# Audio tower on one core: where the next expert tile is turned, and which engines do the middle taps and the skip addition

## What was changed

On TensorE the turn of tile s+1 moves from behind the first products of tile s to a place ahead of them, and no longer waits for that tile's weights; VectorE copies the turned rows ahead of its other work on tile s. In the gated layer the middle tap of all six convolutions moves from VectorE (tensor_scalar) to ScalarE (Identity with scale and bias), behind the Silus of both sequences. The addition of the inner skip moves to GpSimd, which adds the two skips together early; VectorE's last addition then adds that sum.

```diff
@@ gpsimd, gated layer
-                for _ in range(10):
+                for _ in range(5):
+                    yield
+                for l in lanes:
+                    pool.wait_ge(sem("n1_out"), n1(g, l))
+                    nc.gpsimd.tensor_tensor(g_buf(l, "h"), g_buf(l, "h"), g_buf(l, "xl"), ALU.add).then_inc(sem("residual"), 1)
+                for _ in range(5):
                     yield
@@ tensor, experts
                     if there(s, n_tiles):
+                        pe.wait_ge(sem("xt_kept"), base + s + 1)
+                    if there(s + 1, n_tiles):
+                        turn_in(s + 1, (k + 1) % 8)
+                    if there(s, n_tiles):
                         pe.wait_ge(sem("w_kept"), base + s + 1)
-                        pe.wait_ge(sem("xt_kept"), base + s + 1)
...
-                    if there(s + 1, n_tiles):
-                        turn_in(s + 1, (k + 1) % 8)
@@ scalar, gated layer, each of five chunks
+                    for l in lanes:
+                        act.wait_ge(sem("silu"), k1(g, l, c, 5))
+                        to = g_buf(l, "uv")[:, c * TP:c * TP + T] if c < 4 else g_buf(l, "z")
+                        go(to, g_buf(l, f"hs{c % 2}")[:, 1:T + 1], ACT.Identity, bias=vec(gat, CG, "cb", c),
+                           scale=fold[:, 6 + c:7 + c]).then_inc(sem("conv1"), 1)
@@ scalar, gated layer, output convolution
+                for l in lanes:
+                    act.wait_ge(sem("out_silu"), 2 * n1(g, l) - l % 2 - 1)
+                    go(g_buf(l, "z"), g_buf(l, "hs0")[:, 1:T + 1], ACT.Identity, bias=vec(gat, CG, "cb", 5),
+                       scale=fold[:, 11:12]).then_inc(sem("out_silu"), 1)
@@ vector, gated layer
-                        dve.wait_ge(sem("silu"), k1(g, l, c, 5))
-                        ts(dst(l), hs(l)[:, 1:T + 1], fold[:, 6 + c:7 + c], vec(gat, CG, "cb", c), ALU.mult, ALU.add)\
-                            .then_inc(sem("conv12"), 1)
...
+                        dve.wait_ge(sem("conv1"), k1(g, l, c, 5))
+                        stt(dst(l), hs(l)[:, 0:T], taps(l, c)[0], dst(l), ALU.mult, ALU.add).then_inc(sem("conv2"), 1)
...
-                    ts(g_buf(l, "z"), g_buf(l, "hs0")[:, 1:T + 1], fold[:, 11:12], vec(gat, CG, "cb", 5),
-                       ALU.mult, ALU.add).then_inc(sem("out_conv"), 1)
...
-                    tt(g_buf(l, "z"), g_buf(l, "z"), g_buf(l, "xl"), ALU.add).then_inc(sem("out_conv"), 1)
                 for l in lanes:
-                    dve.wait_ge(sem("out_conv"), k1(g, l, 3, 4))
+                    dve.wait_ge(sem("out_conv"), k1(g, l, 1, 2))
+                    dve.wait_ge(sem("residual"), n1(g, l))
                     tt(h3[:, g * L1 + l, 0:T], g_buf(l, "z"), g_buf(l, "h"), ALU.add).then_inc(sem("h_done"), 1)
@@ vector, experts
+                    if there(s + 1, n_tiles):
+                        dve.wait_ge(sem("x_turned"), base + s + 2)
+                        nc.vector.tensor_copy(xt[:, (k + 1) % 4, :], ps[6][:, 0:P]).then_inc(sem("xt_kept"), 1)
                     if there(s, n_tiles) and stage == 0:
...
-                    if there(s + 1, n_tiles):
-                        dve.wait_ge(sem("x_turned"), base + s + 2)
-                        nc.vector.tensor_copy(xt[:, (k + 1) % 4, :], ps[6][:, 0:P]).then_inc(sem("xt_kept"), 1)
```

More of the change, by code:

```diff
@@ L1678, in stage @@
                     for l in lanes:
-                        dve.wait_ge(sem("silu"), k1(g, l, c, 5))
-                        ts(dst(l), hs(l)[:, 1:T + 1], fold[:, 6 + c:7 + c], vec(gat, CG, "cb", c), ALU.mult, ALU.add)\
-                            .then_inc(sem("conv12"), 1)
+                        dve.wait_ge(sem("conv1"), k1(g, l, c, 5))
+                        stt(dst(l), hs(l)[:, 0:T], taps(l, c)[0], dst(l), ALU.mult, ALU.add).then_inc(sem("conv2"), 1)
                     for l in lanes:
[L1683 to L1686, removed]
+                        dve.wait_ge(sem("conv2"), k1(g, l, c, 5))
                         stt(dst(l), hs(l)[:, 2:T + 2], taps(l, c)[1], dst(l), ALU.mult, ALU.add).then_inc(sem("conv3"), 1)
@@ L1743, in stage @@
                 for l in lanes:
-                    dve.wait_ge(sem("out_silu"), n1(g, l))
-                    ts(g_buf(l, "z"), g_buf(l, "hs0")[:, 1:T + 1], fold[:, 11:12], vec(gat, CG, "cb", 5),
-                       ALU.mult, ALU.add).then_inc(sem("out_conv"), 1)
-                for l in lanes:
-                    dve.wait_ge(sem("out_conv"), k1(g, l, 0, 4))
+                    dve.wait_ge(sem("out_silu"), 2 * n1(g, l) - l % 2 + 1)
                     stt(g_buf(l, "z"), g_buf(l, "hs0")[:, 0:T], taps(l, 5)[0], g_buf(l, "z"), ALU.mult, ALU.add)\
@@ L1751, in stage @@
                 for l in lanes:
-                    dve.wait_ge(sem("out_conv"), k1(g, l, 1, 4))
+                    dve.wait_ge(sem("out_conv"), k1(g, l, 0, 2))
                     stt(g_buf(l, "z"), g_buf(l, "hs0")[:, 2:T + 2], taps(l, 5)[1], g_buf(l, "z"), ALU.mult, ALU.add)\
                         .then_inc(sem("out_conv"), 1)
-                for l in lanes:
-                    dve.wait_ge(sem("out_conv"), k1(g, l, 2, 4))
-                    tt(g_buf(l, "z"), g_buf(l, "z"), g_buf(l, "xl"), ALU.add).then_inc(sem("out_conv"), 1)
                 dve.wait_ge(sem("zeroed"), 64)
                 for l in lanes:
-                    dve.wait_ge(sem("out_conv"), k1(g, l, 3, 4))
+                    dve.wait_ge(sem("out_conv"), k1(g, l, 1, 2))
+                    dve.wait_ge(sem("residual"), n1(g, l))
                     tt(h3[:, g * L1 + l, 0:T], g_buf(l, "z"), g_buf(l, "h"), ALU.add).then_inc(sem("h_done"), 1)
```

## The program it belongs to

```python
def _conv_module(x, ln_g, ln_b, w, b, cw, cb):          # gated layer: u, v, qk and out
    xn = layernorm(x) * ln_g + ln_b
    h = silu(xn @ w + b)
    hp = pad(h, 1 frame on each side)
    conv = hp[:, :-2] * cw[:, 0] + hp[:, 1:-1] * cw[:, 1] + hp[:, 2:] * cw[:, 2] + cb
    return h + conv
...
    return _conv_module(gated, out_...) + x              # skip inside the layer
...
h = h + gated_layer(layernorm(h))                        # skip around it
# expert layers, per token with its chosen expert e (first layer one expert, second layer two):
y = gelu(x @ W1[e] + b1[e]) @ W2[e] + b2[e]              # first
y = (silu(x @ W[e]) * (x @ V[e])) @ W2[e]                # second
```

## The kernel as it stood

| what | value |
|---|---|
| median of 3 runs (lowest to highest) | 1393.8 us (1392.89 to 1394.4) |
| profiled execution, its span | 1391.77 us, 1389.8 us |
| busy, share of the span | PE 84%, PEld 59%, DVE 57%, ACT 47%, POOL 21% |
| gated layer, 14 to 280 us, busy us of 266 | PE 218.26, DVE 187.70, ACT 129.44, POOL 39.42 |
| cosine products on GpSimd (L603) during the first pair's end | six from 105.74 us, 7.34 us in all |
| first expert layer, 618 to 634 us, busy us of 16 | PE 14.94, DVE 7.80, ACT 8.82 |
| second expert layer, 1200 to 1280 us, busy us of 80 | PE 80.00, PEld 80.00, DVE 33.45, ACT 47.15 |

### Profiler output for the unedited kernel

How to read it: one execution, slowest core, us unless ns; L and a number is a source line. 1 busy time by engine, 2 the same in 40 slices (tenths; PEclk the granted TensorE clock), 3 DMA queues, 4 the chain that set the end, 5 groups by cost and what they waited for, 6 DMA issues and landing times.

```text
span 1389.8 us, 33123 instructions
## 1 busy us (share of the span) xinstructions
PE 1171.0 (84%) x13172; PEld 813.1 (59%) x13173; DVE 791.5 (57%) x1627; ACT 653.5 (47%) x1079; POOL 294.1 (21%) x329
## 2 busy tenths in 40 slices
PE   6697987879999998878688899978899885999982
PEld 3454544545555555767355555545555554999981
DVE  3786868565666642535556566466756644444445
ACT  3454544434555445544334545444444543555540
POOL 1202112002121240141511212011222413304206
PEclk9899999889999987989689999989999996999995
DMA  7000000031000000121500000000001001212212
GB/s 271 18 1 1 0 1 0 1 120 18 2 2 2 2 22 25 47 84 47 204 3 20 2 20 20 1 19 2 19 14 32 15 11 44 71 45 72 64 38 90
DMA packets 42030, 51.02 MB, mean 37 GB/s; under 512 B 8464, under 2 KB 36112, under 8 KB 40624
## 3 DMA queue, kind: packets, MB, share of 16 engines
q1 hardware_dynamic: 37296, 39.77, 8.7%
q0 software_dynamic: 4608, 9.45, 2.3%
HBM read 31.93 MB, written 17.27 MB: 35 GB/s over the span
## 4 chain that ended last, share of the span: by engine, by line
PE 65%; DVE 17%; ACT 7%; issue 5%; POOL 4%; DMA 2%; DVEq 0%; ACTq 0%; SPq 0%; POOLq 0%
PE ps L713 35%; PE ps L1070 6%; PE ps L1243 3%; PE ps L1122 3%; DVE big L2119 2%; POOL big L637 2%; PE ps L791 2%; PE ps L781 2%; ACT big L1281 2%; PE ps L1240 2%; PE ps L987 2%; PE ps L984 2%; PE ps L970 1%; PE ps L998 1%; DVE big L2140 1%
## 5 line engine op out<-in xcount | busy, mean ns | idle before, releaser
L713 PE MATMUL ps<-big 16*64 16x64 f32 (+6 forms) x5616 | 328.0, 286 | 38.6 <-ACT big L1436 12.3
L713 PEld LDWEIGHTS ps<-big 16*64 16x64 f32 (+4 forms) x5616 | 271.6, 160 | 108.2 <-issue 48.5
L713 PE MATMUL ps<-big,cst 128*128 128x376 f32 (+3 forms) x400 | 160.7, 526 | 52.1 <-ACT big L1369 21.9
L713 PEld LDWEIGHTS ps<-big,cst 128*128 128x128 f32 x400 | 73.3, 205 | 111.0 <-ACT big L1369 31.2
L1281 ACT ACTIVATE big<-ps 128x744 f32<-128x744 f32 (+1 forms) x96 | 75.6, 788 | 91.0 <-PE ps L713 90.0
L1568 DVE TENSOR_REDUCE big<-ps 128x2 f32<-128x742 f32 (+1 forms) x96 | 88.6, 928 | 49.3 <-PE ps L713 37.1
L1070 PE MATMUL ps<-big 128*128 x832 | 113.0, 279 | 3.2 <-DVE big L1923 1.4
L2119 DVE TENSOR_TENSOR big<-ps,cst 128x768 f32<-128x768 f32 x64 | 58.3, 953 | 97.1 <-PE ps L713 97.1
L713 PE MATMUL ps<-big,lay 128*128 128x376 f32 x256 | 102.4, 537 | 12.9 <-DVE big L2140 7.7
L1436 ACT ACTIVATE big<-big 128x1024 f32 (+1 forms) x104 | 92.7, 892 | 39.6 <-PE ps L713 26.2
L637 POOL DMA_INDIRECT big<-slot_y,slot_no x72 | 68.1, 945 | 194.6 <-DMA slot_y<-big 173.9
(11 more groups left out here) (227 smaller groups left out, 1981.9 us busy)
## 6 DMA issues: line engine op xcount, KB each, us to landing
big<-slot_x SPq DMA_DIRECT2D x26, 256.0 KB
slot_y<-big SPq DMA_DIRECT2D x26, 256.0 KB
lay<-in_lay SPq DMA_DIRECT2D x8, 581.0 KB, 3.8
slot_x<-h_all SPq DMA_DIRECT2D x4, 1024.0 KB, 13.2
big<-in_w SPq DMA_DIRECT2D x2, 2048.0 KB, 10.7
big<-in_xcol SPq DMA_DIRECT2D x8, 289.8 KB
big<-in_wa SPq DMA_DIRECT2D x1, 2048.0 KB, 7.8
big<-in_wb SPq DMA_DIRECT2D x1, 2048.0 KB, 12.2
```

Source lines behind the costliest of these rows:

```text
L713: return mm(out, w, x, start=True, stop=True)
```

## A guess before measuring

Gated layers bound by VectorE only in places, elsewhere by TensorE or GpSimd cosine products; VectorE close to the first expert period, TensorE full in the second. 2 + 1.5 + 1 + 3 = 7.5 us off 1393.8; said 1386.5, range 1379 to 1393.

## On the chip

New time over old: 0.9884, so faster.

The changed kernel takes 1375.91 us (median of 6 runs, 1372.26 to 1381.35) against 1393.91 us (6 runs, 1387.4 to 1395.37) before, 18.0 us less by the medians. The ratio of the times is 0.9884, with a 95% interval of 0.9864 to 0.9904, which is 16.2 us (13.4 to 19.0). The profiled execution took 1372.26 us, the shortest of the six; its span is 19.3 us shorter than that of before. The runs of one kernel differ by 7 to 14 us, and the longer ones have the lower mean granted clock of TensorE: 27 runs of the kernel before go from 1386.24 us at 0.921 to 1398.97 us at 0.913, so a difference of a few microseconds between two single traces need not come from the change.

A forecast was written before the change was run, and what follows sets the result against it.

The forecast's parts named there:

- The sum: Whole kernel: gains of 2 + 1.5 + 1 + 3 = 7.5 us off 1393.8, giving 1386.3 us.
- 2 + 1.5 + 1: Gated layers: 2 us from the first pair's convolutions, 0.5 us net for each middle three, 1 us for the last pair's tail.
- First expert layer: TensorE stands 0.26 us per tile until the next rows' copy ends; the earlier turn removes this wait; counted 3 us.
- the halving: First expert layer: VectorE with register loads is close to the 2.27 us period, so 0.13 us over some 25 tiles.
- Second expert layer: TensorE is busy 80.00 of 80 us there, so nothing is gained.
- First pair's convolutions: Gated layer, five chunks at 2.83 us: VectorE then needs 2.06 per chunk, ScalarE 2.34, giving about 2 us.
- Ends of the pairs: Skip additions (2.53 us for two) leave VectorE, against ScalarE delays: 0.5 us net for each middle three, 1 us for the last.
- 2.4 us of delay per pair: Pair ends: Identities delay the previous logarithm about 1.2 us, and the gamma and GpSimd products by as much.

## Looking back

### Why the prediction was too small

I forecast 1386.5 us, 7.5 us less; the kernel took 1375.9, 18.0 us less. The direction was right, the size was not, and the time lies outside the range of 1379 to 1393.

- **Main cause.** The two moves in the expert layers (TensorE's turn of the next tile's rows and VectorE's copy of them, both ahead of this tile's work) are worth about three times what I forecast for them. The sum has 3 us; in the traces of before and after these layers became 8.5 us shorter, 6.7 in the first and 1.8 in the second, and with these moves alone the kernel took 1382.8 us against 1394.5, 11.7 us less. Most of the rest of the excess goes with TensorE's granted clock, which the sum puts at nothing: the softmax layer, whose code did not change, became 5.4 us shorter in the same traces, with the clock in its end at 0.75 for 0.66.
- **The clock between runs.** The kernel before, unchanged, took 1386.2 us at a mean granted clock of 0.921 and 1399.0 at 0.913. With the gated layer's changes alone the kernel took 1380.8 us, 13.7 us less than before, but its runs also had the higher clock (0.923 on average, for 0.917). A straight line of time against mean clock through all 104 runs, with one offset per kernel, falls 1.1 us for each 0.001 of clock. By this estimate, at equal clock, the expert layers' moves give 10 us, the gated layer's changes 5 (the sum has 2 + 1.5 + 1), and both together 13.5, each to about 1.5 us. So at equal clock the parts nearly add; that they gave 11.7 and 13.7 us singly and only 18.0 together goes mostly with the clock. Why the runs with the gated layer's changes alone had the higher clock is not shown.
- **First expert layer: right mechanism, and this is the step that failed: the halving.** I said that TensorE waits 0.26 us per tile for the copy of the next rows, and then halved the gain because VectorE with its register loads seemed close to the period: 0.13 us on 25 tiles, 3 us. The period fell from 2.27 to 1.98 us, 0.29 us per tile, and the layer was 6.7 us shorter. VectorE's register loads had been waited for inside one chain (products, bias addition, load, copy, products); with the copy fed by a turn made ahead of the products, they run beside the products, and TensorE no longer stands. It takes both moves: with the copy moved alone the kernel took 1396.6 us and with the turn moved alone 1394.2, against 1394.5 before. With one of them the copy still depends on this tile's products, through the turn or through the bias addition.
- **Second expert layer: wrong.** I read TensorE busy 80.00 of 80 us in its middle and counted nothing. The layer became 1.8 us shorter, at its start, where no tile has run ahead yet: before, 0.69 us (1171.06 to 1171.75) of turn and copy stood between the first tile's products and the second's, and TensorE stood another 0.43 ahead of the third's; after, only 0.11 us of turn stands in either place.
- **First pair's convolutions: right.** I forecast 2 us; the period fell from 2.83 to 2.08 us per chunk, and from the first products to ScalarE's first operation behind the convolutions the pair took 13.4 us for 16.1 (27.93 to 41.34, for 26.94 to 43.06), 2.7 us less. ScalarE did not hold it at 2.34 as I had added up from the durations of single operations: its operations overlap, and two Silus and two Identities start again after 2.08 us (31.70 to 33.78).
- **Ends of the pairs: the net was too large.** I forecast 0.5 us for each of three pairs and 1 for the last, 2.5 in all, from the skip additions gone against 2.4 us of delay per pair by the middle taps, which are Identity operations on ScalarE now. From TensorE's first product (13.60 us before, 14.29 after) to the start of the last addition the gated layer became 3.3 us shorter, 2.7 of which are the first pair's convolutions, so about 0.6 us is left for the ends. With the skip additions alone moved to GpSimd the gated layer ended 7.2 us earlier (293.2 for 300.4) and the kernel took 1381.5 us; with the middle taps alone moved to ScalarE it ended 4.7 us later, in spite of the shorter convolutions, and the kernel took 1394.4. At the first pair's end the delay costs more than the 1.2 us of two Identities: TensorE stood 3.35 us in place of 2.19 ahead of its next products and then ran them at a granted clock of 0.50 and 0.65 in place of 1.00, 2.84 + 4.13 us in place of 1.51 + 2.66 with the taps alone, another 2.8 us, and 2.84 + 2.80 in the whole change, another 1.5.
- **Softmax layer: not in the sum at all.** Its end took 42.8 us before and 38.6 after, with the granted clock at 0.66 and 0.75; with the gated layer's changes alone it took 33.6 us at 0.90, and with the skip additions alone 42.7. Four copies on VectorE ahead of the changed kernel's last addition, 1.05 us of delay, left a kernel of 1383.6 us for 1375.9, with a mean clock of 0.915 for 0.920; its softmax end took 44.5 us at 0.62. That a later start lengthens this stretch is not shown by it, since the one trace is of that kernel's longest run (1387.1 us) and the other of the changed kernel's shortest (1372.3).
- **What stays open.** What decides the granted clock in the softmax layer was not found: there is one trace for each kernel, and starts 1.0 us apart (495.7 and 496.7) went with 38.6 and 33.6 us. The medians of 5 to 10 runs bear out the times, not the single stretches. The 3.1 us that the traces show in the linear layers and their gate are not assigned.

### What to carry to other kernels

When an engine waits for a copy, follow the whole ring of waits through the queues in program order: here the wait left the ring only when the copy depended on nothing of the same tile, and moving the producer or the consumer alone gave nothing (1396.6 and 1394.2 us for 1394.5). An operation that is moved to an idle engine is paid for by what stands behind it in that engine's queue; here the move that put nothing in front of anything (skip sums on GpSimd, early) gave 12.0 us, 7.2 of them in its own layer, and the move that put 1.2 us in front of a waited-for logarithm gave none. Where TensorE's granted clock is below 1 in a stage, that stage can change its length though its code does not: compare stages cut at the same events with the clock beside the length, compare whole runs at equal mean clock, and take more than one trace before a start or a cause is read from it.

### What the runs showed of the hardware that was not expected

The softmax end, the same products in the same order, took between 33.6 and 44.5 us in nine traces, at a granted clock between 0.90 and 0.62. In the one of 44.5 us, that of the changed kernel with the four copies, TensorE ran at 1.2 GHz from 515 to 540 us while it was busy nearly all the time:

```profile
515.00:540.00 25.00, 24.11 (x176) 13.71 (x178) 1.50 (x3) 7.71 (x12) 4.79 (x5) 0.50 0.13 38
```

That is 24.11 us busy of 25 at 0.50, so a busy TensorE and the low clock go together here. The Trainium skill, TensorE: Matmul & The Clock Gate, section "Part 1: The HAM clock gate", says that the window of the gate is free-running and does not start with the kernel, so that the same kernel can come out differently; the runs agree that it can (the unchanged kernel took 1386.2 to 1399.0 us, at a mean clock of 0.921 to 0.913), and no run shows the window itself.
